# A sort of edge keys ahead of attention scores in batches of 160, and the last product of a second attention by features

### What does this kernel compute?

```python
# tokens: two wavelet levels, resize, linear
return feat @ W + b
# first attention
A = softmax(einsum('bia,bja->bij', Kx, Qx), axis=1); res = einsum('bij,bie->bje', A, Vx)
# second attention, one step (T = 64 steps, rho and x_t carried)
x_t = X_DECAY * x_state + relu(v_prev @ Dx.T);  x_t = x_t / max(sum(abs(x_t)), L1_EPS)
y_t = relu(_ln(einsum('bdn,bn->bd', rho, x_t)) @ Dy.T) * relu(x_t)
v_star = _ln(y_t @ E.T)
# graph: M = 16384 nodes, of which the tokens are the first 4096
e = leaky_relu(a_src[src] + a_dst[dst], 0.2)
alpha = softmax of e over the edges with the same dst (and a loop)
agg = segment_sum(h[src] * alpha, dst, M)
```

### What does the change do?

The histogram gives 28 low values to ScalarE instead of 24, and makes the first two batches of signs earlier. The weights of the first attention and of the experts are loaded during the first stage. In the second stage the batch is 160 keys, without branches for more; the sort comes before the score maxima, one-hots and counting before the attention's output, four of the ten look-ups before the expert loop, and the sends lie inside the loop. In the second attention the product with E is formed with E as weights, by features, for each quarter of the states as soon as it is emptied, copied by ScalarE and turned by TensorE.

```diff
-SIGNS = 24
+SIGNS = 28
-SORTED = 256
+SORTED = 160
...
+                G.a0.load(A, sp)
+                G.e0.load(A, sp)
...
                 for j in range(8):
-                    if j == 4:
-                        signs_of(0)
+                    if j % 4 == 0:
+                        signs_of(j // 4)
...
-                for q in range(1, NS):
+                for q in range(2, NS):
                     signs_of(q)
...
+                for j in range(RB):
+                    count_round(j, early)
+                add(zero, zero).then_inc(rank_mm, 1)
+
                 pe.wait_ge(folded, 1)
...
-                m, n = batch_rounds(G, pe)
-                for j in range(ALWAYS):
-                    count_round(j, early)
-                for js in ASKED:
-                    with pe.If(m - early * RB > js[0]):
-                        for j in js:
-                            count_round(j, early)
-                add(zero, zero).then_inc(rank_mm, 1)
...
-                    if n >= LOOKED + 4:
-                        send(n - LOOKED - 4)
+                    if n >= N + 2 - MADE:
+                        send(n - N - 2 + MADE)
...
+                w.constants(dve)
+                sort_batch(f0)
                 for g in range(NG):
                     dve.wait_ge(s_mm, g + 1)
...
-                sort_batch(f0, 0)
-                w.constants(dve)
                 w.fold(dve, G.ident)
...
                 bins(o)
+                for j in range(RB):
+                    one_hots(o, j)
+
+                dve.wait_ge(s_exp, NC)
...
-                    if n_e < LOOKED:
-                        look_up(o, n_e)
+                    if n < RB - AHEAD:
+                        look_up(o, n + AHEAD)
...
-                    if n_e > LOOKED + 1:
-                        make(n_e - LOOKED)
+                    if n >= N - MADE:
+                        make(n - N + MADE)
...
-                        for g in range(NH2):
-                            ins = pe.matmul(G.bank[k][:, i * D:(i + 1) * D], X[:, g, c * P:(c + 1) * P], Ew[:, g, :],
-                                            start=(g == 0), stop=(g == NH2 - 1))
+                    for u in range(2):
+                        for g in range(NH2):
+                            ins = pe.matmul(G.bank[6][rows_of(u), :], Ew[:, g, :], of_group(X, 4 * k + 2 * g + u),
+                                            start=(g == 0), stop=(g == NH2 - 1), skip_group_check=True)
+                    ins.then_inc(vt_mm, 1)
+
+                def v_to_tokens(k):
+                    pe.wait_ge(vt_s, k + 1)
+                    if k >= 1:
+                        pe.wait_ge(lnw.x_ready, k)
+                    for i in range(CPT):
+                        ins = pe.transpose(G.bank[7][:, i * P:(i + 1) * P], VT[:, k % 2, i * P:(i + 1) * P], G.ident[:, :])
                     ins.then_inc(v_mm, 1)
```

### Where does the old version spend its time?

One profiled execution on the slowest core, in us unless ns is written; L12 is line 12 of the kernel. 1 busy time (PEld: TensorE's weight loads), 2 busy tenths in 40 slices (PEclk: granted clock), 3 DMA queues, 4 the chain that ended last, 5 costly groups with the idle time before them and its releaser, 6 DMA issues. The chain is left out here.

```text
span 932.1 us, 10924 instructions
## 1 busy us (share of the span) xinstructions
PE 466.3 (50%) x3581; PEld 361.3 (39%) x3581; DVE 606.7 (65%) x2312; ACT 214.9 (23%) x450; POOL 212.2 (23%) x214
## 2 busy tenths in 40 slices
PE   5955675665158776567579987414003970000000
PEld 5744675645037111346368867403002760000000
DVE  4999799847684997449468775537965122240687
ACT  2346958036120231001200010112001320000121
POOL 0000000000000000000100000047777777735704
PEclk9998887877557896789786775557555975555555
DMA  8000000010000000000000000020101011301002
GB/s 176 1 1 2 1 1 2 1 29 19 4 0 3 1 1 1 2 1 1 23 0 1 1 1 1 7 41 10 10 10 43 10 11 10 42 5 41 10 1 45
DMA packets 30787, 13.26 MB, mean 14 GB/s; under 512 B 25322, under 2 KB 30058, under 8 KB 30450
## 3 DMA queue, kind: packets, MB, share of 16 engines
q1 hardware_dynamic: 21664, 9.04, 3.9%
q0 software_dynamic: 6144, 2.37, 3.3%
q10 hardware_dynamic: 2904, 0.98, 0.7%
HBM read 8.48 MB, written 3.90 MB: 13 GB/s over the span
## 5 line engine op out<-in xcount | busy, mean ns | idle before, releaser
L1960 POOL DMA_INDIRECT gathered<-node_table,list_src_i x160 | 161.3, 1008 | 50.5 <-issue 50.5
L461 PE MATMUL bank<-dst_one_hot 128*128 128x128 bf16 x1024 | 72.9, 245 | 51.2 <-DVE dst_one_hot L529 30.3
L461 PEld LDWEIGHTS bank<-dst_one_hot 128*128 128x128 bf16 x1024 | 71.6, 112 | 52.8 <-DVE dst_one_hot L529 31.1
L529 DVE TENSOR_SCALAR dst_one_hot<-dst_hi 128x256 bf16<-128x256 bf16 x512 | 76.6, 437 | 9.2 <-PE bank L461 8.5
L404 ACT ACTIVATE dst_one_hot<-dst_lo,sign_edges 128x256 bf16<-128x256 bf16 x192 | 77.7, 514 | 15.8 <-PE bank L461 15.8
L2002 PE MATMUL bank<-e_w,e_hidden 128*128 128x64 f32 x256 | 37.3, 318 | 74.5 <-DVE expert_out L2320 73.3
L2002 PEld LDWEIGHTS bank<-e_w,e_hidden 128*128 128x128 f32 x256 | 36.5, 232 | 77.7 <-DVE expert_out L2320 73.4
L529 DVE TENSOR_SCALAR dst_one_hot<-dst_lo 128x256 bf16<-128x256 bf16 x320 | 47.7, 443 | 0.0
L2168 DVE SCALAR_TENSOR_TENSOR bank<-list_node_one_hot,node_rows_own,bank 128x192 f32<-128x192 bf16 x124 | 43.3, 419 | 1.1
L876 PE MATMUL bank<-z_then_h,e_w 64*64 64x512 f32 x128 | 24.6, 850 | 32.1 <-DVE res_and_probs_t_then_h2w L1285 32.1
L2320 DVE TENSOR_TENSOR expert_out<-bank,e_b 128x512 f32<-128x512 f32 x16 | 11.0, 691 | 43.1 <-PE bank L2002 42.9
(11 more groups left out here) (424 smaller groups left out, 1087.3 us busy)
## 6 DMA issues: line engine op xcount, KB each, us to landing
gathered<-node_table,list_src_i POOLq DMA_INDIRECT x160, 2.4
segment_table<-segment_rows SPq DMA_DIRECT2D x3, 768.0 KB, 3.4
dst_one_hot<-in_L_ffn_edge_index SPq DMA_DIRECT2D x2, 1024.0 KB, 7.1
out_dram<-edge_keys_then_tokens SPq DMA_DIRECT2D x4, 256.0 KB, 2.6
images<-in_x SPq DMA_DIRECT2D x2, 441.0 KB
images<-in_x ACTq DMA_DIRECT2D x2, 441.0 KB
e_w<-in_L_ffn_W SPq DMA_DIRECT2D x6, 128.0 KB, 2.7
node_rows<-segment_table,segment_end_i POOLq DMA_INDIRECT x32, 2.4
```

The lines of the kernel that those rows point to most:

```text
L461: ins = pe.matmul(G.bank[0][:, 0:P], hot[u][:, b, 0:64, i:i + PAIR], hot[u][:, b, 64:P, i:i + PAIR], start=False, stop=True, skip_group_ch ...
L529: ins = dve.tensor_scalar(hot[q % 2][:, :, at + v, :], x, float(v), None, ALU.is_equal)
L1960: pool.indirect_dma_start(Gt[:, j, :], None, A["table"], bass.IndirectOffsetOnAxis(ap=G.src_i[:, j:j + 1], axis=0)).then_inc(gat[g // per_ ...
```

### What were the times without the change?

| | before |
|---|---|
| time, median of 3 runs | 935.16 us |
| profiled execution, its own time and span | 933.87 us, 932.1 us |
| busy: VectorE (DVE) | 606.7 us (65%) |
| busy: TensorE matmuls (PE) | 466.3 us (50%) |
| busy: ScalarE (ACT), GpSimd (POOL) | 214.9 us (23%), 212.2 us (23%) |
| mean granted TensorE clock | 0.706 |

### What was predicted before the run?

VectorE was taken to bound the first half; gains in three places running one after another, 9 + 28 + 10 = 47 us, gave 888 us, with a range of 868 to 910 us.

### What happened to the run time?

The kernel now needs 5.9% less time.

The changed kernel took 877.96 us (median of 10 runs, 873.1 to 884.77) where the kernel before took 932.85 us; the ratio is 0.9405, with a 95% interval of 0.9374 to 0.9436. In the two profiled executions the span fell from 932.1 to 870.2 us. The page after: span, busy times, and the slices of the span.

A forecast was written before the change was run, and what follows sets the result against it.

The forecast's parts named there:

- 9 us in the histogram: First stage: fewer comparisons on VectorE and a shorter wait for TensorE's counting, together taken as 9 us saved.
- 28 us in the second stage: Sort and experts: two thirds of 42 us of VectorE's waits counted as saved, 28 us.
- 10 us in the last product of the second attention: Second attention: product by features instead of 27.6 us by tokens, partly hidden, plus turns and copies; 10 us saved.
- the sends now start one iteration further behind the making: Expert loop: reason given for VectorE's 28.2 us of waits before making placement matrices to shrink.
- 42 us of VectorE's waits: Sort and experts: 28.2 us before making, 9.9 us for the first second-layer product, 4.3 us of skipped branches.
- TensorE's load: Expert loop: TensorE limits the last ten iterations; in the unfavourable case its added load returns the 28 us.
- the 25 us forecast: Second stage: ScalarE's exponentials start some 25 us later because VectorE sorts before the scores.
- the one-hots fill the gap: Second stage: VectorE's one-hots occupy the gap left by exponentials starting some 25 us later.
- the earlier start of the signs: Histogram: first two sign batches brought forward should shorten VectorE's 8.5 us wait for TensorE's counting; part of 9 us.
- the four values moved to ScalarE: Histogram: 32 fewer VectorE comparisons at 0.15 us save 4.8 us; ScalarE gains 13 us of work but had idle time.
- a way to the other side: Histogram: ScalarE becomes the limit by 13 us, one part of the unfavourable case of about 945 us.
- the price of the 32 instructions: Second attention: product by features put at about 12 us, from a shape of 16 instructions at 5.8 us.

### Why was the prediction right, and where a step of it was wrong?

The forecast was 888 us, with a range of 868 to 910 us, as a sum of three gains: 9 us in the histogram, 28 us in the second stage (sort and experts), 10 us in the last product of the second attention. The time was 877.96 us. In the two traces these three parts gained 14.0, 30.6 and 13.6 us, so the direction and the places held. But one reason was stated the wrong way round, two terms were too small, and the 28 us came out near in part by luck: some of the waits it counted moved instead of going, and others that it had not counted went.

**The main cause: the distance from making to sending.** To send keys to their owners, VectorE makes one-hot placement matrices and TensorE multiplies with them. The forecast counted on most of VectorE's 28.2 us of waits before making such matrices going away, and they did: none of them is left in the changed kernel. But it said that the sends now start one iteration further behind the making. They moved two iterations nearer. There are two buffers, so VectorE makes matrix q + 2 only when matrix q is sent. Before, that send stood in TensorE's program behind an expert product which itself needed VectorE's gating of the same iteration, and VectorE reached the next gating only after the making: gating, product, send and making ran one after another, and iterations took about 12 us. One such iteration of the kernel before, from the timelines of both engines (gating L1285, product L876, send L889, making L1273):

```profile
380.92 1.40 DVE L1285 SCALAR_TENSOR_TENSOR res_and_probs_t_then_h2w<-bank,e_low,h_and_v_then_places 128x512 f32<-128x512 f32 x2
382.38 1.98 PE L876 MATMUL bank<-z_then_h,e_w 64*64 64x512 f32 x8 [4.38 <-DVE res_and_probs_t_then_h2w L1285]
384.29 4.61 PE L889 MATMUL bank<-h_and_v_then_places,rank_prod_then_keyed 128*128 128x192 bf16 x32
388.94 1.76 DVE L1273 TENSOR_TENSOR h_and_v_then_places<-ranks_iota,rank_twice 128x3072 bf16<-128x3072 bf16 x1 [6.62 <-PE bank L889]
...
392.89 1.40 DVE L1285 SCALAR_TENSOR_TENSOR res_and_probs_t_then_h2w<-bank,e_low,h_and_v_then_places 128x512 f32<-128x512 f32 x2
```

With the sends two iterations earlier, matrix q is sent by the time that VectorE wants its buffer. That change of place alone, in the kernel before, took it from 932.51 to 912.66 us and the wait from 28.2 to 1.0 us; the old place alone put back into the changed kernel took it from 877.96 to 925.54 us, with 53.3 us of waits. By either measure it is the largest single part of the gain.

**TensorE as the limit of the last iterations.** The forecast listed 42 us of VectorE's waits (28.2 before making, 9.9 for second-layer products, 4.3 for branches) and took TensorE's load, above all, to return a third of them. The stretch from the first step on the ranks to the sums of the norm holds 373 TensorE instructions in the kernel before, and as many in that kernel with only the sends moved nearer (in this order; span, busy PE, PEld, DVE, ACT, POOL with counts, clock, DMA):

```profile
353.59:436.53 82.94, 54.62 (x373) 33.94 (x369) 53.24 (x73) 8.99 (x13) 0.38 (x1) 0.77 0.00 1
355.26:416.93 61.67, 44.44 (x373) 31.64 (x373) 53.10 (x72) 8.99 (x13) 0.38 (x1) 0.85 0.01 2
```

The stretch shrank by 21.3 us. VectorE's busy time stayed, and TensorE's fell by 10.2 us for as many instructions, at a granted clock of 0.85 instead of 0.77. In the changed kernel more expert iterations lie in the last stretch:

```profile
331.00:388.00 57.00, 54.48 (x439) 33.04 (x440) 52.98 (x72) 11.37 (x17) 0.00 (x0) 0.96 0.01 2
```

TensorE is busy for 96% of it (54.48 of 57 us) and VectorE for 93% (52.98), at a granted clock of 0.96. So TensorE is close to a limit there, as forecast, but VectorE is as close, and the clock that rose with TensorE's fuller program was no term of the forecast.

**The sort first.** ScalarE's exponentials began 28.5 us later, counted from the stage's start (17.1 us before, 45.6 us after), near the 25 us forecast. The forecast let the one-hots fill the gap that they leave. They did not fill it all: VectorE waited 8.9 us in one piece for the turns of the features, which TensorE reached only after the attention's output and the counting of keys. That output took TensorE 13.75 us at a granted clock of 0.50, where it had taken 8.10 us at 0.89 before; with the maxima first it took 13.76 us too, so the order is not what slowed it. From the centring of the weights to the feature means the changed kernel needs 20.1 us more than before, with the one-hots now inside; it gains 34.3 us in the two stretches up to the ranks. With the maxima put back ahead of the sort the time was 876.43 us, the same within the intervals: the new order costs about what it hides.

**The histogram: 9 us expected, 14.0 us measured** in the start of the second stage. The term that was mis-sized is the earlier start of the signs. With only that undone the kernel took 891.73 us, 13.8 us more, with a wait of 12.8 us, and its second stage began at 187.22 us, where the kernel before began it at 187.65 us. So with the signs late, the four values moved to ScalarE are worth next to nothing: the 5.0 us by which VectorE's one-hots shrink (124.3 to 119.3 us) are lost again in a wait that is 4.3 us longer (12.8 - 8.5). The other edits of that stage are part of this comparison. ScalarE had come nearer to being the limit there, which the forecast named as a way to the other side: TensorE waited 26.3 us for its signs with the signs late, 20.9 us in the kernel before, and not at all in the changed kernel. Whether the four values add anything once ScalarE starts early is not shown; no run had the early start with the old share.

**The last product: 10 us expected, 17.1 us measured** when the product by tokens was put back. The mis-sized term is the price of the 32 instructions: the forecast took 12 us from a shape that ran at 5.8 us for 16; they took 7.8 us (4 x 1.94), and the turns back 2.6 us (4 x 0.66). The forecast had no term for the clock in that step: the 16 instructions ran at a granted clock of 0.62, and 16 of their shape took 3.65 us at 1.00 in the changed kernel. By tokens the product ran at a granted clock of 0.50, the lower of the two levels (1.2 GHz), with weight loads busy nearly all of the time; by features all four parts ran at 1.00 (by tokens in the kernel before, then the first part in the changed kernel):

```profile
549.70:577.30 27.60, 27.57 (x128) 27.38 (x128) 12.14 (x38) 1.89 (x3) 0.00 (x0) 0.50 0.00 1
```

```profile
502.00:504.00 2.00, 1.94 (x10) 0.66 (x10) 2.00 (x4) 0.00 (x0) 0.00 (x0) 1.00 0.04 8
```

With the product by tokens put back the kernel took 895.02 us, 17.1 us more; with the product by features kept but begun after the last state was emptied it took 884.05 us, 6.1 us more. So about 11 us come from the form and about 6 us from the early start. The traces' gain over the kernel before is smaller, 13.6 us: six sort rounds of VectorE now stand ahead of the y products, in a stretch that grew by 4.0 us, and they stayed there when the product by tokens was put back. The Trainium skill, TensorEngine Tiling (Array Packing), section When to Use Tiling, advises for a right operand of at most 64 columns to swap the weights with the streamed operand and, at 64, to use two column tiles; the product with E has 64 columns and was changed just so, and the traces agree: 27.57 us of TensorE before, 7.8 us after, where half of 27.57, an estimate for the upper level of the clock, would still be 13.8 us.

**Counting and branches.** The forecast took VectorE's wait of 9.5 us for a second-layer product to come from the counting of keys just before it, and put the counting ahead of the gates. The longest such wait fell to 2.2 us, but most of the counting was not hidden by its move: it took TensorE about 15 us in both kernels (279.8 to 295.2 us before, 251.8 to 266.9 us after), and now the turns stand behind it, with the 8.9 us. In return more waits at branches went than forecast: the 4.3 us of VectorE after the sort became 1.3 us, and two others, 2.6 and 2.1 us at the branches of look-ups and one-hots, are gone. The Trainium skill, Runtime: NRT & Kernel Launch, section Instruction fetch mechanics, names taken branches whose target must first be fetched as one cause of such waits; the traces show the waits and their shrinking, not their inner cause.

**What stays open.** The three parts measured singly, 19.9 us in the old kernel and 17.1 and 13.8 us in the changed one, come to 50.8 of the 54.9 us. That they come so near does not show that the gains add up: the place of the sends alone was worth 47.6 us when it was undone in the changed kernel, and with that number the three come to 78.5 us. The shorter batch, the branches, the earlier look-ups and the counting were not measured singly.

### What carries over to other kernels?

With n buffers between two engines, write down for each buffer which instruction frees it, what stands ahead of that instruction in its engine's program, and whether any of that waits for work that the filling engine does after the fill; if so, the buffers are serialised, and it pays to move the freeing instruction up in its program. Before moving work from a busy engine to an idle one, look at when the idle one starts: an earlier start was worth 13.8 us here, and the shifted work without it next to nothing. A product with few output columns is worth trying with the small operand as weights: here, with 64 columns, that form saved about 11 us.

### What did the runs show that was not expected?

Loading the weights of attention and experts in the stage before gained nothing up to the centring of the first weights (10.1 us from the stage's start before, 10.35 us after). VectorE had waited 5.9 us for a transfer there; that wait is 1.4 us now, but then VectorE waits 6.3 us for GpSimd's first instruction of the stage, which came 12.9 us after the end of GpSimd's last one in both kernels (idle time and releaser in brackets; before, then after):

```profile
194.53 0.29 POOL L823 IOTA ranks_iota<- 128x192 bf16 x1 [12.93 <-issue]
```

```profile
181.61 0.29 POOL L835 IOTA ranks_iota<- 128x192 bf16 x1 [12.96 <-issue]
```

It waited for nothing that the profile shows, and why it starts so late was not tried.
